# Order of the work in the last rounds of a graph layer: difference before total, sources first on ScalarE, and no filler transposes on TensorE

**Profiler page.** How to read it: one execution, slowest core, us unless ns; L and a number is a source line. 1 busy time by engine, 2 the same in 40 slices (tenths; PEclk the granted TensorE clock), 3 DMA queues, 4 the chain that set the end, 5 groups by cost and what they waited for, 6 DMA issues and landing times.

```text
span 1662.4 us, 30274 instructions
## 1 busy us (share of the span) xinstructions
PE 1615.9 (97%) x7943; PEld 1324.4 (80%) x7943; DVE 1568.1 (94%) x4200; ACT 1250.6 (75%) x2071; POOL 1076.1 (65%) x1184
## 2 busy tenths in 40 slices
PE   5999999999999999999999999999999999999985
PEld 4788888888888888888888878888888888888864
DVE  7888899999999999999999999999999999999985
ACT  3688777777778787877778787877777787878762
POOL 0555777777777777777777777777777773222432
PEclk8999999999999999999999999999999999999988
DMA  3598988898888888898888888888888888888861
GB/s 130 154 286 250 238 248 249 243 265 255 259 249 269 250 248 262 260 265 257 270 256 263 264 258 252 251 271 254 269 260 264 257 264 260 263 260 259 274 225 58
DMA packets 147701, 410.98 MB, mean 247 GB/s; under 512 B 47617, under 2 KB 47995, under 8 KB 147398
## 3 DMA queue, kind: packets, MB, share of 16 engines
q1 hardware_dynamic: 99700, 313.48, 57.3%
q0 software_dynamic: 46768, 95.52, 24.0%
q10 hardware_dynamic: 1058, 0.01, 0.0%
HBM read 183.48 MB, written 231.22 MB: 249 GB/s over the span
## 4 chain that ended last, share of the span: by engine, by line
PE 89%; DVE 6%; ACT 2%; issue 2%; DMA 0%; POOLq 0%; SPq 0%; DVEq 0%; ACTq 0%
PE pR L1445 11%; PE pR L1448 11%; PE pR L1444 11%; PE pT L1516 10%; PE pL L1448 10%; PE pL L1445 10%; PE pL L1444 10%; PE pA L1444 5%; PE pA L1445 5%; PE pA L1448 5%; PE pA L1516 2%; DVE z_T_lo L827 1%; DVE z_src L952 1%; DVE z_src L907 0%; ACT z_src L1310 0%
## 5 line engine op out<-in xcount | busy, mean ns | idle before, releaser
L563 POOL DMA_INDIRECT dense_edges<-rec_stage x504 | 613.1, 1216 | 221.4 <-issue 184.0
L1254 ACT ACTIVATE z_rows<-x_rows,xst_rs_nm 128x511 f32<-128x511 f32 x392 | 297.0, 806 | 108.5 <-DVE xst_rs_nm L794 107.4
L1444 PE MATMUL pL<-ws_hi,z_T_hi 128*128 128x512 f32 x784 | 319.4, 407 | 3.5 <-DVE ws_lo L765 3.5
L1444 PE MATMUL pR<-ws_hi,z_T_hi 128*128 128x512 f32 x784 | 317.7, 405 | 0.0
L1445 PE MATMUL pL<-ws_lo,z_T_hi 128*128 128x512 f32 x784 | 312.0, 398 | 0.0
L1445 PE MATMUL pR<-ws_lo,z_T_hi 128*128 128x512 f32 x784 | 310.3, 396 | 0.0
L1254 ACT ACTIVATE out_rows<-y_rows,yst_rs_nm 128x512 f32<-128x512 f32 x392 | 297.3, 810 | 0.0
L818 DVE BATCH_NORM_STATS2 yst_bn<-y_rows 128x6 f32<-128x512 f32 x392 | 270.6, 690 | 6.8
L823 DVE BATCH_NORM_STATS2 xst_bn<-x_rows 128x6 f32<-128x512 f32 x392 | 264.0, 674 | 1.3 <-issue 1.3
L1270 ACT ACTIVATE z_T_hi<-pT 128x1024 fp32r<-128x1024 f32 x196 | 200.2, 1021 | 85.0 <-PE pT L1516 84.2
L827 DVE TENSOR_TENSOR z_T_lo<-pT,z_T_hi 128x1024 fp32r<-128x1024 f32 x196 | 237.4, 1211 | 4.5 <-ACT z_T_hi L1270 4.5
(11 more groups left out here) (181 smaller groups left out, 2765.2 us busy)
## 6 DMA issues: line engine op xcount, KB each, us to landing
pass_b_sums<-sums SPq DMA_DIRECT2D x196, 514.0 KB
x_rows<-in_x SPq DMA_DIRECT2D x196, 512.0 KB
result<-out_rows SPq DMA_DIRECT2D x196, 512.0 KB
dense_edges<-rec_stage POOLq DMA_INDIRECT x504
early_rows<-in_x SPq DMA_DIRECT2D x1, 1792.0 KB, 10.5
src_rows<-in_x,edge_idx POOLq DMA_INDIRECT x100, 6.1
dst_sums<-pass_b_sums,edge_idx POOLq DMA_INDIRECT x93
result<-outa_rows,node_idx POOLq DMA_INDIRECT x93
```

Source lines behind the costliest of these rows:

```text
L563: pool.indirect_dma_start(out=dense[:, :], out_offset=bass.IndirectOffsetOnAxis(ap=STG[:, u, j, 3:4], axis=0), in_=STG[:, u, j, 0:3], in_o ...
L1254: return a.activation(to, rows, ACT.Identity, bias=st[4][:, slot, t:t + 1], scale=st[3][:, slot, t:t + 1])
L1444: m_.matmul(bank, chunk(hi, k), w_hi[:, k, :], start=start and k == K_ORDER[0], stop=False)
```

**Old kernel.**

| what | value |
|---|---|
| time before, median of 3 runs | 1664.34 us (1663.92 to 1664.61) |
| the profiled execution's own time | 1664.22 us |
| its span in the trace | 1662.4 us |
| PE busy | 1615.9 us (97%) |
| DVE busy | 1568.1 us (94%) |
| ACT busy | 1250.6 us (75%) |
| POOL busy | 1076.1 us (65%) |

**Task.**

```
def reference(x, src, dst, W_l, b_l, W_r, gamma, beta):      # x: 50000 x 512, f32; 62500 edges
    h = layer_norm(x, gamma, beta)
    summed = segment_sum(h[src], dst)                        # 50000 of the edges are self loops
    mean = summed / max(count(dst), 1)
    out = relu(mean @ W_l.T + b_l + h @ W_r.T) + x
    return layernorm(x + out)
```

**Change tried.** From round `TAIL` on, VectorE does the difference of the selecting window before the total of the window ahead of it, and the source bias of the gathered window at the end of the round in place of the beginning of the next. In round `TAIL` itself it scales the sources before the statistics of the ending window. ScalarE writes the source rows before the output rows in round `TAIL`, and in later rounds those of the gathered window behind the root of the totalled one, ahead of its output. TensorE no longer does the transposes of the identity.

```
--- before.py
+++ after.py
@@ -1045,21 +1045,19 @@
 
                 if q >= TAIL:
                     if q == TAIL:
+                        sources_scaled()
                         if ending.exists():
                             scale_of(ya, ending, a_ysd, a_yrs, a_ynm, ending.times(1, 1))
-                        scaled(selecting)
-                    if selecting.exists():
-                        source_bias(selecting)
                     if gathered.exists():
                         source_stats(gathered)
                         source_aggr(gathered)
-                    total()
                     if selecting.kind == MANY:
                         same_dst(selecting)
                     if selecting.kind == TWO:
                         second_source_added(selecting)
                     if selecting.exists():
                         minus_difference(selecting)
+                    total()
                     rectified_window()
                     if totalled.exists():
                         window_y_stats(totalled)
@@ -1071,7 +1069,9 @@
                     if totalled.exists():
                         window_y_aggr(totalled)
                     counts_inverted()
-                    scaled(gathered)
+                    if gathered.exists():
+                        scaled(gathered)
+                        source_bias(gathered)
                     if totalled.exists():
                         scale_of(ya, totalled, a_ysd, a_yrs, a_ynm, totalled.times(1, 1))
                     return
@@ -1361,15 +1361,16 @@
 
                 first, second = steps_of(q)
                 if q == TAIL:
+                    root_of_sources()
                     root_of_window()
-                    root_of_sources()
+                    sources()
                     step_b(first, nothing, nothing, nothing, out_of_window, nothing)
                 if q >= TAIL:
                     wide_dst()
-                    sources()
                     root_of_sources(gathered)
                     high_part()
                     root_of_window(totalled)
+                    sources(gathered)
                     out_of_window(totalled)
                     return
                 def three_high():
@@ -1553,10 +1554,6 @@
                     for t in range(PAIR):
                         tile(t)
 
-            def kept_busy(times):
-                for _ in range(times):
-                    m_.transpose(PT[1][:, 0:LANES], ident[:, :], ident[:, :])
-
             def differences_transposed(w):
                 pe.wait_ge(a_diff, w.times(1, 1))
                 if w.plus(-1).exists():
@@ -1597,10 +1594,7 @@
                     if gathered.kind == MANY:
                         dst_columns(gathered)
                     if selecting.exists():
-                        kept_busy(5)
                         window_product(selecting)
-                    if gathered.exists():
-                        kept_busy(6)
                     return
                 first, second = steps_of(q)
                 step_b(first)
```

**Outcome.** Run time stayed within half a per cent, down by 0.3%.

| | before | changed |
|---|---|---|
| median | 1664.34 us (7 runs) | 1658.52 us (7 runs) |
| lowest to highest | 1662.31 to 1664.73 us | 1658.35 to 1659.79 us |
| the profiled execution's own time | 1664.22 us | 1659.79 us |
| its span in the trace | 1662.4 us | 1658.1 us |

The ratio is 0.997, with a 95% interval of 0.9959 to 0.9981: faster by 0.2 to 0.4%. The profiled execution of the changed kernel is the slowest of its seven, so the two traces explain 4.4 us; the medians lie 5.8 us apart.

The account below looks back on a forecast made before the run. In the final 50 of 1662 us no engine is full; six windows run serially through a ScalarE, VectorE and TensorE chain. Savings of 3.4 us less 0.4 us charged: 1664.3 - 3.0 = 1661.3 us, range 1659.4 to 1664.0.

Parts of the forecast that it names:

- 1.3 us for the first of these rounds: First late round: with scale and sources first, the difference comes earlier and the first product ends only about 1.3 us earlier.
- 2.1 us for the last four windows: Later rounds: the difference can lie under the previous product; estimated 2.1 us saved, summed over the last four windows.
- the 0.4 us charged against them: Without filler transposes, one product of twelve matmuls runs at half clock, mostly hidden under VectorE's work; 0.4 us charged.
- The output rows of ScalarE did delay the high part as forecast: First late round: ScalarE's output rows delay the high part, so the first product ends only about 1.3 us earlier.
- the 1614.1 forecast: First late round: with scale and sources first, the difference should come at about 1614.1, where it began at 1616.05 before.
- the pace was VectorE's, as forecast: Later rounds: VectorE's own work sets the pace, 5.0 us, or 6.5 to 7.2 with a second source or shared destinations.
- The strongest way to the other side: Half clock through all last four products: rounds some 6.9 instead of 6.4 us, kernel about 1665.0 us; slower given 0.07.

**Why the time fell by more than was forecast.**

**The main cause.** In the last rounds VectorE did the total of one window ahead of the difference of the next, and the total needs the product of its window. Six products are computed in these rounds. Ahead of the third and the sixth, the total waited for the product before (1.90 and 1.49 us) and the difference stood behind it, so product, total, difference, transposes and high part stood in one line. With the difference ahead of the total, the difference is computed while the product runs. With only the total put back ahead of the difference (and the filler transposes kept, with which the last four products ran at the full clock) the kernel took 1662.5 us in place of 1658.7: 3.8 us. In the traces, the stretch from the end of the second product to the end of the sixth took 25.49 us before, 22.97 us in the changed order, and 25.56 us with the total put back: the whole gain of the last four windows hangs on the place of the total. Whether the difference could come so early without the earlier source biases and rows of these rounds was not tried.

The second cause lies in the first of these rounds, where ScalarE now writes the source rows ahead of the output rows. With only this round in its old order the kernel took 1661.4 us: 2.65 us by the medians; in the trace the second product began 2.2 us later, of which 0.45 us came from transposes at the half clock. So the place of the total weighs more by the medians and by the traces, though the intervals of the two runs overlap. The two add to more than the 5.2 us of the order as a whole (1663.9 to 1658.7). The likely reason, argued from single traces, is that they overlap in the first round: with the total put back the second product began 1.0 us later there too, since a slow first product then held the difference back.

**The forecast was faster by 3.0 us, 1661.3 us; 1658.5 us was measured, and 1659.3 us in a larger set of runs.** The mechanism was the one forecast. The step that failed is the size of its gains: 1.3 us for the first of these rounds and 2.1 us for the last four windows were both too small, and the 0.4 us charged against them was not seen in the medians. Point by point:

- *In the first of these rounds the product, the second of the six, ends 1.3 us earlier.* It began 1.92 us earlier, counted from the first transposes, in both profiles of the changed kernel. In the first of them it ended 1.69 us earlier, as it ran 4.58 us there and 4.35 us before, both mostly at the half clock. The output rows of ScalarE did delay the high part as forecast: it began at 1615.51, right behind them, though its transposes were done at 1615.08. So that the difference came at 1613.61, half a microsecond ahead of the 1614.1 forecast, decided nothing; the end of the output rows did, and the high part came 2.04 us earlier than before.
- *The last four windows save 2.1 us.* They saved 2.52 us in the trace, all of it in the two rounds where the total had waited (1.72 and 0.94 us). In the two between, with the second source and the shared destinations, the pace was VectorE's, as forecast: their differences came at 1626.58 and 1633.54, 7.0 us apart, and together they lost 0.14 us.
- *A charge of 0.4 us for the half clock, since the fillers go.* The medians don't show it: with the fillers put back the changed order took 1658.73 us, without them 1658.52 and 1659.26 us in two sets of runs, and so small a charge is within their scatter. The traces differ. In one profile of the changed kernel none of the last four products fell to the half clock; in the other the fifth fell midway and took 4.57 in place of 2.99 us, of which 0.8 us came through, because that round waits for VectorE in part. That is the kind of event forecast, one product mostly hidden, in one of two executions.
- *The strongest way to the other side: the clock stays at half.* This is real, but in the old order. The kernel before without its fillers took 1668.25 us, 4.3 us more, and its second, fifth and sixth products ran longer by 1.1, 1.6 and 1.6 us. There the total, and with it the difference, waited 3.0 and 3.1 us for the second and the fifth of them. In the changed order with the total put back first, giving up the fillers cost 5.5 us (1662.5 to 1668.05).

Together, 3.4 us were forecast before the charge; these two terms gave 4.2 us in the trace, and the spans 4.3 us. The rest up to the 5.8 us between the first medians is not in the two traces, as the profiled execution was the slowest of its set; the larger set gave 4.65 us. Part of it may be the clock of the second product, which the forecast had only as a cost: in the second profile of the changed kernel it ran at the full clock, 3.00 in place of 4.58 us. That execution took 1659.30 us; without the 0.8 us of its fifth product it would be 1658.5 us, an estimate, and that the fastest executions are of this kind is not shown. The range given, down to 1659.4 us, was too narrow on the fast side for a kernel whose own executions lie between 1658.35 and 1661.05 us.

**What stays open.** What decides whether the clock holds through these rests. In the old order without fillers three of the last five products lost it in part or in whole; in two traces of the changed order, of the same five products, one did in each. The rests directly ahead do not decide it alone: the fifth product stood behind rests of 2.05 and 0.78 us in both traces of the changed kernel, and held the full clock in one and fell midway in the other.

**What to carry to other kernels.**

Where an engine works in program order, put what the next stage waits for ahead of what waits for the stage before: an instruction that waits for a product holds up everything behind it, whether that needs the product or not. Filler work on TensorE is worth what its clock is worth in that order of work: 4.3 us here while the product stood in the line of waits, nothing measurable once the next difference no longer waited for the product. Try such filler work anew in each order: giving it up lost 4.3 us in the old order and nothing measurable in the new one.

**What the runs showed of the hardware.**

A rest of TensorE does not always cost the clock. In the changed kernel a rest of 2.33 us, with another of 0.78 us behind the transposes, was followed by a product at a granted clock of 1.00, and in the kernel before without its fillers rests of 2.45 and 0.78 us by one that fell to 0.50 midway (a matmul 0.43 in place of 0.23 us). Executions of one and the same kernel differ in it: the second product of the changed kernel took 4.58 us in one and 3.00 us in the other, and its fifth 2.99 and 4.57 us. Filler transposes on TensorE do not always keep the clock either: with them, the second product of the changed order still took 4.58 us. The Trainium skill, page "TensorE: Matmul & The Clock Gate", section "What's actually happening", says that the number of matmuls at the low clock varies from run to run of one kernel; the two traces agree, with 4.58 and 3.00 us for the same twelve matmuls.
